# Expert tiles of a routed feed-forward: weights as the stationary side, fetched per tile by a register-addressed DMA

## What was changed

The roles in a tile's first product are exchanged. The two matrices (128 x 512) of the tile's expert are brought from DRAM to one of four fixed buffers by a DMA whose source address is in a register of SyncE. Four matmuls load 128 columns of them each and move the 128 tokens, so the results stand with the hidden features on the partitions. The silu and the product keep that form, and the down product uses `hids` directly; the two transposes and the copy to `hTs` are gone. Four PSUM banks take the first product where two did, and `hids` has three buffers. TensorE still takes the down matrix by a register; the registers of the second half's 15 tiles are now loaded one at a time in the first 15 iterations, where one call loaded them all at iteration 8. SyncE's program mixes the weight transfers with the reads of rows and results. GpSimd's root for the next normalisation is placed two tiles earlier, VectorE's normalisation one tile earlier.

```diff
--- before.py
+++ after.py
@@ -1875,8 +1875,8 @@
         sil2 = [part(arenaB, 8576, S), part(xt_flat, 0, S), part(xt_flat, S, S)]
         xs = part(arenaB, 0, NT2, ROW)
         rows = [part(arenaB, (NT2 + 2 * TB * b) * ROW, 2, TB, ROW) for b in range(NB)]
-        xsT, hTs, sils = part(packed["dft"], 1664, 2, S), part(packed["dft"], 2688, 2, HE), part(packed["dft"], 3200, 3, HE)
-        hids = part(packed["ffn0"], 0, 2, HE)
+        xsT, sils = part(packed["dft"], 1664, 2, S), part(packed["dft"], 3200, 3, HE)
+        hids = part(packed["ffn0"], 0, 3, HE)
         ys = [part(arenaB, 6528, TILES, P), part(arenaB, NT2 * ROW, TILES, P)]
         home = sb("home", P, NB, 16, dt=U32)
         back = [part(diag[:].rearrange("p i h c -> p (i h c)"), 0, 2 * TB, D), part(vfilm[:].rearrange("p b n -> p (b n)"), 0, 2 * TB, D)]
@@ -1887,10 +1887,13 @@
             return again[0], again[1] + n
 
         rows_ready = (heads_ready, NB)
+        w_in = [loaded["ffn0"], loaded["l2"], (masks_loaded, 32), (bias_rows, 48 + 16 * NB)]
+        wtile = [part(tmp2[:].rearrange("p t d -> p (t d)"), 0, 2 * HE), part(tmp2[:].rearrange("p t d -> p (t d)"), 2 * HE, 2 * HE),
+                 part(packed["dft"], 0, 2 * HE), part(packed["dft"], 2 * HE, 2 * HE)]
         oh_clear, oh_ready, rank_mm, slot_ready, woff_ready = (x2_ready, NB), (em_ready, NT), (am_mm, NT), (w_ready, NT // 2), (xk_ready, NT)
-        xs_turned, tile_up, tile_turned, tile_down = (film_mm, 2 * NT), (sc_mm, 4 * NT), (sc_turned, 4 * NT), (pv_mm, 2 * NT)
+        xs_turned, tile_up, tile_down = (film_mm, 2 * NT), (sc_mm, 4 * NT), (pv_mm, 2 * NT)
         xsT_ready, tile_silu, ys_ready = (amT_ready, NT), (sc_exp, 4 * NT), (film_ready, NT)
-        tile_hid, tile_hT = (sc_max, 4 * NT), (pT_dve, 2 * NT)
+        tile_hid = (sc_max, 4 * NT)
         xs_in = [loaded["ctx"], loaded["rows"], loaded["s4"], loaded["dft"]]
         ys_out = [sem(f"ys_out{b}") for b in range(NB)]
         back_in = [loaded["head0"], loaded["cols"]]
@@ -1969,28 +1972,31 @@
                     ins.then_inc(down_mm, 1)
             return off
 
-        def pe_offsets(pe, b):
+        def pe_offsets(pe, b, j0=0, j1=TILES):
 
             pe.wait_ge(*past(woff_ready, b + 1))
-            return nc.values_load_multi_w_load_instructions(woff[0:1, b, 0:TILES], engines=(mybir.EngineType.PE,), min_val=0, max_val=(NE - 1) * WE,
+            return nc.values_load_multi_w_load_instructions(woff[0:1, b, j0:j1], engines=(mybir.EngineType.PE,), min_val=0, max_val=(NE - 1) * WE,
                                                             skip_runtime_bounds_check_because="WE times a count of at most NE - 1 comparisons that hold")[1]
 
         def pe_tiles(pe, off):
 
             for i in range(NT2 + 2):
-                if i == 2 * len(TILE_GROUPS):
-                    off.extend(pe_offsets(pe, 1))
+                if i < TILES:
+                    off.extend(pe_offsets(pe, 1, i, i + 1))
                 if i < NT2:
                     g = OF2[i]
                     i0 = GROUPS2[g][0]
                     if i == i0:
                         pe.wait_ge(*past(xsT_ready, g + 1))
-                    if i < 2:
+                    if i < 4:
                         pe.wait_ge(hid_ready, NSTEP)
                     else:
-                        pe.wait_ge(*past(tile_hid, i - 1))
-                    nc.tensor.matmul(bank[i % 2][:], xsT[:, g % 2, (i - i0) * P:(i - i0 + 1) * P], V["moe"][:, bass.ds(off[i], 2 * HE)],
-                                     start=True, stop=True).then_inc(tile_up[0], 1)
+                        pe.wait_ge(*past(tile_hid, i - 3))
+                    pe.wait_ge(*past(w_in[i % 4], 16 * (i // 4 + 1)))
+                    for c in range(4):
+                        ins = nc.tensor.matmul(bank[i % 4][:, c * P:(c + 1) * P], wtile[i % 4][:, c * P:(c + 1) * P],
+                                               xsT[:, g % 2, (i - i0) * P:(i - i0 + 1) * P], start=True, stop=True)
+                    ins.then_inc(tile_up[0], 1)
                     if i == i0 + 1 and g + 1 < NG2:
                         pe_turn_tiles(pe, g + 1)
                     if i == NT2 - 3:
@@ -2000,21 +2006,15 @@
                     pe_scores3(pe, 0, i - NT2)
                 t = i - 2
                 if t >= 0:
-                    pe.wait_ge(*past(tile_hT, t + 1))
+                    pe.wait_ge(*past(tile_hid, t + 1))
                     if t < 2:
                         pe.wait_ge(moe_added, len(SHARED) - 1 + t)
                     else:
                         pe.wait_ge(*past(ys_ready, t - 1))
                     for c in range(2):
-                        ins = nc.tensor.matmul(bank[4 + t % 2][:, 0:P], hTs[:, t % 2, c * P:(c + 1) * P],
+                        ins = nc.tensor.matmul(bank[4 + t % 2][:, 0:P], hids[:, t % 3, c * P:(c + 1) * P],
                                                V["moe"][:, 2 * HE + c * P:NE * WE][:, bass.ds(off[t], P)], start=(c == 0), stop=(c == 1))
                     ins.then_inc(tile_down[0], 1)
-                t = i - 1
-                if 0 <= t < NT2:
-                    pe.wait_ge(*past(tile_hid, t + 1))
-                    for c in range(2):
-                        ins = nc.tensor.transpose(bank[2 + t % 2][:, c * P:(c + 1) * P], hids[:, t % 2, c * P:(c + 1) * P], ident)
-                    ins.then_inc(tile_turned[0], 1)
 
         def act_rows(act, b):
 
@@ -2061,7 +2061,7 @@
                     act.wait_ge(*past(tile_up, i + 1))
                     if i >= 3:
                         act.wait_ge(*past(tile_hid, i - 2))
-                    nc.scalar.activation(sils[:, i % 3, :], bank[i % 2][:, 0:HE], ACT.Silu).then_inc(tile_silu[0], 1)
+                    nc.scalar.activation(sils[:, i % 3, :], bank[i % 4][:, 0:HE], ACT.Silu).then_inc(tile_silu[0], 1)
                     if i - 1 in FIRST2 and OF2[i] + 1 < NG2:
                         act_xsT(act, OF2[i] + 1)
                 if i == NT2 - 2:
@@ -2095,22 +2095,47 @@
             nc.gpsimd.indirect_dma_start(out=A[f"ys_scratch{b}"], out_offset=bass.IndirectOffsetOnAxis(ap=home[:, b, j:j + 1], axis=0),
                                          in_=ys[b][:, j, :], in_offset=None).then_inc(ys_out[b], 16)
 
+        def sync_weights(sp, i0, i1):
+
+            for i in range(i0, i1):
+                b, j = i // TILES, i % TILES
+                if j == 0:
+                    sp.wait_ge(*past(woff_ready, b + 1))
+                at = nc.values_load_multi_w_load_instructions(woff[0:1, b, j:j + 1], engines=(mybir.EngineType.SP,), min_val=0, max_val=(NE - 1) * WE,
+                                                              skip_runtime_bounds_check_because="WE times a count of at most NE - 1 comparisons that hold")[1][0]
+                if i >= 4:
+                    sp.wait_ge(*past(tile_up, i - 3))
+                sp.dma_start(wtile[i % 4], A["moe"][:, bass.ds(at, 2 * HE)]).then_inc(w_in[i % 4][0], 16)
+
+        def sync_rows_in(sp, b):
+
+            sp.wait_ge(scattered[b], 16 * 2 * TB)
+            if b:
+                for g in range(len(TILE_GROUPS)):
+                    sp.wait_ge(*past(xs_in[g], 16))
+            for g, (i0, i1) in enumerate(TILE_GROUPS):
+                sp.dma_start(xs[:, b * TILES + i0:b * TILES + i1, :], A[f"xs_scratch{b}"][i0 * P:i1 * P, :].rearrange("(j p) d -> p j d", p=P)
+                             ).then_inc(xs_in[g][0], 16)
+
+        def sync_back(sp, b):
+
+            sp.wait_ge(ys_out[b], 16 * TILES)
+            for k in range(2):
+                sp.dma_start(back[b][:, k * TB:(k + 1) * TB, :], A[f"ys_scratch{b}"][k * S:(k + 1) * S, :].rearrange("(q p) d -> p q d", p=P)
+                             ).then_inc(back_in[b][0], 16)
+
         def sync_tiles(sp):
 
             sp.wait_ge(pv2_mm, NT)
-            for b in range(NB):
-                sp.wait_ge(scattered[b], 16 * 2 * TB)
-                if b:
-                    for g in range(len(TILE_GROUPS)):
-                        sp.wait_ge(*past(xs_in[g], 16))
-                for g, (i0, i1) in enumerate(TILE_GROUPS):
-                    sp.dma_start(xs[:, b * TILES + i0:b * TILES + i1, :], A[f"xs_scratch{b}"][i0 * P:i1 * P, :].rearrange("(j p) d -> p j d", p=P)
-                                 ).then_inc(xs_in[g][0], 16)
-            for b in range(NB):
-                sp.wait_ge(ys_out[b], 16 * TILES)
-                for k in range(2):
-                    sp.dma_start(back[b][:, k * TB:(k + 1) * TB, :], A[f"ys_scratch{b}"][k * S:(k + 1) * S, :].rearrange("(q p) d -> p q d", p=P)
-                                 ).then_inc(back_in[b][0], 16)
+            sp.wait_ge(bias_rows, 48 + 16 * NB)
+            sync_weights(sp, 0, 4)
+            sync_rows_in(sp, 0)
+            sync_weights(sp, 4, 10)
+            sync_rows_in(sp, 1)
+            sync_weights(sp, 10, 24)
+            sync_back(sp, 0)
+            sync_weights(sp, 24, NT2)
+            sync_back(sp, 1)
 
         def vec_route_scores(dve, st, b):
```

(22 more changed lines are left out.)

## The computation

```python
def _ffn(x, w1, w2, w3):                      # w1, w3: (256, 128), w2: (128, 256)
    return silu(x @ w1.T) * (x @ w3.T) @ w2.T
shared = sum(_ffn(xf, sw1[i], sw2[i], sw3[i]) for i in range(2))
logits = xf @ router_w.T + expert_bias        # (1024, 8)
rw, sel = top_k(logits, 2)
rw = softmax(rw)
combine = einsum('tk,tke->te', rw, onehot(sel))
for e in range(8):
    out = out + combine[:, e, None] * _ffn(xf, w1[e], w2[e], w3[e])
out = out + shared
```

## The kernel as it stood

| what | value |
|---|---|
| median of 3 runs | 530.29 us (529.65 to 531.14) |
| the profiled execution's own time | 529.56 us |
| its span in the profile | 527.7 us |
| mean granted TensorE clock | 0.935 |
| busy: TensorE matmul, weight load, VectorE, ScalarE, GpSimd | 87%, 61%, 71%, 53%, 41% |
| chain that ended last: PE, DVE, POOL, ACT, issue, DMA | 64%, 13%, 11%, 5%, 4%, 2% |

### Profiler output for the unedited kernel

How to read it: one execution, slowest core, us unless ns; L and a number is a source line. 1 busy time by engine, 2 the same in 40 slices (tenths; PEclk the granted TensorE clock), 3 DMA queues, 4 the chain that set the end, 5 groups by cost and what they waited for, 6 DMA issues and landing times.

```text
span 527.7 us, 9443 instructions
## 1 busy us (share of the span) xinstructions
PE 457.0 (87%) x3051; PEld 319.8 (61%) x3051; DVE 374.4 (71%) x1359; ACT 280.5 (53%) x890; POOL 214.2 (41%) x242
## 2 busy tenths in 40 slices
PE   3970589999988899998798989998999999799776
PEld 2420489899653476667555645776665665387745
DVE  3799988946567276784567868888564466888576
ACT  2698467630422576661334634664334556888353
POOL 4999996030122720000220363211656566423242
PEclk9665569999999999999969999999999999899999
DMA  7207000000438000000001140000134121100001
GB/s 262 80 1 311 2 2 2 2 1 1 159 111 356 1 2 1 2 1 2 1 0 34 42 119 0 1 2 1 41 108 124 38 81 37 40 2 0 2 0 41
DMA packets 16215, 26.56 MB, mean 50 GB/s; under 512 B 2148, under 2 KB 13604, under 8 KB 15623
## 3 DMA queue, kind: packets, MB, share of 16 engines
q1 hardware_dynamic: 14694, 22.93, 12.6%
q0 software_dynamic: 1472, 3.03, 1.7%
HBM read 21.14 MB, written 6.81 MB: 53 GB/s over the span
## 4 chain that ended last, share of the span: by engine, by line
PE 64%; DVE 13%; POOL 11%; ACT 5%; issue 4%; DMA 2%; SPq 0%; ACTq 0%; DVEq 0%; POOLq 0%
PE bank L1992 5%; PE bank L270 3%; PE bank L1055 3%; PE bank L2366 3%; PE bank L792 3%; PE bank L1101 3%; PE bank L1082 3%; PE bank L2009 3%; PE bank L2332 2%; PE bank L706 2%; PE bank L1725 2%; DVE arenaB L440 2%; PE bank L263 2%; PE bank L1698 2%; PE bank L874 1%
## 5 line engine op out<-in xcount | busy, mean ns | idle before, releaser
L270 PE MATMUL bank<-in_ctx 128*128 128x512 f32 (+2 forms) x130 | 43.1, 461 | 0.0
L219 POOL TENSOR_SCALAR rtmp<-mv 128x4 f32<-128x4 f32 x12 | 3.0, 253 | 96.3 <-DVE mv L198 77.7
L2095 POOL DMA_INDIRECT ys_scratch<-arenaB,home x30 | 28.9, 964 | 19.0 <-ACT arenaB L2054 17.6
L1992 PE MATMUL bank<-arenaA,in_dft 128*128 x60 | 30.6, 594 | 1.2 <-issue 1.2
L2409 ACT ACTIVATE arenaB<-bank,arenaB 128x77 f32<-128x77 f32 x88 | 27.2, 356 | 5.5 <-DVE arenaB L2446 5.5
L270 PEld LDWEIGHTS bank<-in_ctx 128*128 128x128 f32 x130 | 21.2, 195 | 14.6 <-issue 13.7
L1112 DVE TENSOR_REDUCE nmax<-bank 128x1 f32<-128x512 f32 x32 | 20.5, 684 | 13.2 <-PE bank L1055 13.2
L2215 DVE TENSOR_TENSOR in_ffn<-in_dft,bank 128x256 f32<-128x256 f32 x30 | 12.6, 420 | 22.4 <-ACT in_dft L2064 22.1
L440 DVE MATCH_REPLACE8 arenaB<-arenaB 128x77 f32<-128x77 f32 x128 | 26.8, 222 | 0.0
L2009 PEld LDWEIGHTS bank<-arenaA,in_dft 128*128 128x128 f32 x120 | 15.7, 190 | 13.8 <-issue 13.7
L1165 ACT ACTIVATE arenaB<-bank,nmax 128x512 f32<-128x512 f32 x32 | 21.7, 683 | 4.3 <-DVE nmax L1112 2.6
(11 more groups left out here) (511 smaller groups left out, 1374.3 us busy)
## 6 DMA issues: line engine op xcount, KB each, us to landing
arenaA<-in_moe_dram SPq DMA_DIRECT2D x1, 3840.0 KB, 11.7
in_dft<-in_dft_dram SPq DMA_DIRECT2D x1, 2048.0 KB, 7.6
in_dft<-in_head_dram SPq DMA_DIRECT2D x1, 2048.0 KB, 7.4
arenaA<-in_l_dram SPq DMA_DIRECT2D x1, 2048.0 KB, 16.0
xs_scratch<-in_spare_dram SPq DMA_DIRECT2D x2, 975.0 KB
arenaB<-xs_scratch SPq DMA_DIRECT2D x6, 260.0 KB, 3.4
vw_scratch<-in_dft SPq DMA_DIRECT2D x32, 38.5 KB
arenaB<-vw_scratch SPq DMA_DIRECT2D x2, 576.0 KB, 4.8
```

The lines of the kernel that those rows point to most:

```text
L270: nc.tensor.matmul(bank[into][:, 0:width], ident, packed["ctx"][:, 0:width], start=True, stop=True)
L1992: nc.tensor.matmul(bank[i % 2][:], xsT[:, g % 2, (i - i0) * P:(i - i0 + 1) * P], V["moe"][:, bass.ds(off[i], 2 * HE)], start=True, stop=Tr ...
L2095: nc.gpsimd.indirect_dma_start(out=A[f"ys_scratch{b}"], out_offset=bass.IndirectOffsetOnAxis(ap=home[:, b, j:j + 1], axis=0), in_=ys[b][:, ...
```

## Expected

The prediction took the expert tiles' chain of waits to run almost wholly on TensorE, at 1.53 us a tile. Its terms, -5.7 - 1.1 - 3 + 4.5 + 1.3 = -4.0 us, gave 526.3 us, range 519.5 to 535.

## On the chip

The kernel needs nearly the same time, 0.49% less.

| what | before | changed |
|---|---|---|
| median | 530.0 us | 527.44 us (522.67 to 529.5 over 16 runs) |
| ratio to the kernel before | 1 | 0.9951, 95% interval 0.9933 to 0.9969 |
| span of the profiled execution | 527.7 us | 524.5 us |

The kernel is 2.6 us faster, 0.5% of its time. First the stage of the expert tiles, in windows of the changed kernel's span. The columns are the stretch and its length, then busy time of PE, PEld, DVE, ACT and POOL with instruction counts, the granted TensorE clock, the DMA share and GB/s.

What follows compares the result with a forecast made beforehand.

Steps and rivals of the forecast that it cites:

- The first product costs 0.89 us, the transposes go, 5.7 us over 30 tiles.: Expert tiles on TensorE: eight matmul records take 0.89 us, transposes vanish, 1.34 us a tile, saving 5.7 us.
- Fifteen single register loads cost 0.3 us each, 4.5 us.: Between TensorE's matmuls: 15 single loads, partly hidden behind queued work, add 0.3 us each, 4.5 us.
- The burst cost 1.1 us.: TensorE in the expert tiles: the burst of 15 register loads cost 1.1 us of issue and is gone.
- The wait for the normalisation was 4.4 us, and 3 us of it go.: TensorE, 433.25 to 437.70 us: the wait for the first half's normalisation was 4.4 us; asking earlier saves 3 us.
- The weights just fit; waits of 1.3 us.: DMA of 256 KB a tile: four buffers just suffice; sharing the queue with rows and read-back adds about 1.3 us.
- What follows the tiles waits for their last result, so the gain arrives whole.: After the expert tiles: later work waits for the last tile's result, so the whole 4.0 us saving should arrive.
- The slower case: Expert tiles: single loads cost 1.1 us each, 16.5 us, and SyncE feeds late; about 538 us, chance of slower 0.24.
- the sum of -4.0: Expert tiles, all terms together: -5.7 - 1.1 - 3 + 4.5 + 1.3 us.

## Review

### Why the total was close while its terms were not

The prediction was 526.3 us, 4.0 less than before; 2.6 less were measured. The main cause of the measured gain is not the one that the change is named after. The kernel before with only the register loads spread out and the first half's normalisation asked for earlier took 526.01 us, 0.9949 of the time (0.9918 to 0.9980). The whole change measured 0.9951. The exchange of roles without these two took 1.0023 (0.9991 to 1.0055). These two small moves take away the two pauses of TensorE in the tiles of the kernel before, 1.2 us at the burst of register loads and 0.9 us at the normalisation, and with them the slower matmuls behind each: the tiles took 51.9 us on TensorE in place of 55.0, without a gap. The register loads alone gave 0.9967 (0.9945 to 0.9989). The exchange of roles frees TensorE of another 6.3 us of work (from 51.9 us busy in the tiles to 45.6), and loses most of it again: 3.7 us in pauses for the weights, and 1.2 us in GpSimd's queue at the end. With the weight transfers left out the kernel took 521.26 us, 0.9859 (0.9821 to 0.9896).

- **"The first product costs 0.89 us, the transposes go, 5.7 us over 30 tiles."** The price per tile was right: the trace shows 0.89 and 0.45 us, 1.34 a tile. TensorE's busy time in the stage fell by 7.0 us (52.76 to 45.78), more than the sum said. About 0.8 us of it belongs to the two small moves, with which the kernel before was busy for 51.9 us; the rest is above 5.7 because the down product of some of the old tiles took 0.53 us and not 0.45.
- **"Fifteen single register loads cost 0.3 us each, 4.5 us."** Wrong, and the largest error. They cost nothing: 0.31 us for each load of one register, behind queued matmuls; no pause of TensorE stands at any of them. Nor does the kernel before with single loads pause there; it took 0.9967 of the time. I had bounded one load by the 1.1 us of "issue" in the chain; the trace's own row for the line of the load has 1.74 us for fifteen, 0.12 us for each register.
- **"The burst cost 1.1 us."** Nearly right. TensorE paused 1.2 us there, and the chain shows a little less because it left TensorE for ScalarE and VectorE just before. But that price belongs to the old order of work: in the changed kernel with the burst and the old places of root and normalisation put back, TensorE was idle for only 0.2 us at the burst.
- **"The wait for the normalisation was 4.4 us, and 3 us of it go."** Misread. I took the gap between two TensorE pieces of the chain as idle time, but the chain had gone over to other engines while TensorE worked on. TensorE's own rows of the kernel before, with the idle time in brackets:

```profile
433.29 1.02 PE L1992 MATMUL bank<-arenaA,in_dft 128*128 x2
434.15 0.64 PE L2009 MATMUL bank<-arenaA,in_dft 128*128 x4
434.62 0.38 PE L2016 MATMUL bank<-in_ctx,in_ffn 128*128 128x128 f32 x2
434.84 1.02 PE L1992 MATMUL bank<-arenaA,in_dft 128*128 x2
436.72 1.31 PE L263 MATMUL bank<-in_ctx,xn 128*128 128x128 f32 x4 [0.86 <-DVE xn L233]
```

  The wait was 0.9 us, and the four records behind it took 1.31 us where they took 0.60 with no wait ahead of them. Both went: asking for the normalisation earlier, on top of the single register loads, took 1.9 us off the tiles on TensorE, not 3. In the time of the whole kernel these 1.9 us are not shown: the ratio fell by 0.0018, within the intervals.
- **"The weights just fit; waits of 1.3 us."** Mis-sized. One pause of 3.3 us at tile 10 and one of 0.5 at tile 24. The transfers of 256 KB landed in 3.3 to 3.5 us in the median, as the 3.4 us of similar reads said. But tile 10's was issued some 3 us after its buffer came free (near 400.3, at the end of tile 6's product), because the wait for the second half's scatter, four reads and a register load stood ahead of it in SyncE's program, and it took 4.73 us behind the 1 MB of the reads. With the transfers of tiles 10 and 11 put ahead of the reads the pause moved to tile 12 (2.7 us, 0.9930 of the time); with the reads spread between the transfers the longest pause was 1.8 us (0.9914). With no transfers at all the kernel took 521.26 us, 0.9859; the feeding costs 4.9 us in all.
- **"What follows the tiles waits for their last result, so the gain arrives whole."** Not whole. Of 5.7 us on TensorE 4.5 reached the last scatter home. GpSimd's 1.26 us for each scatter is well below the old 1.53 us of a tile, but nearly the new 1.34. So behind the root for the next normalisation (432.01 to 433.37) it no longer catches up: it sends scatters back to back to the end, and the last one leaves 2.1 us after TensorE is done, 0.9 us in the kernel before.
- **The slower case** put single loads at 1.1 us each and had SyncE feed too slowly throughout. Neither happened: SyncE's loads took 0.27 us each, and outside the two pauses the tiles ran at 1.34 us.

The errors offset one another: 4.5 us of cost that did not exist and 0.6 us too little for the products, against 1.1 us too much for the normalisation, 2.5 us of pauses too few and 1.2 us lost in GpSimd's queue. With them the sum of -4.0 becomes -4.3 us, and the stage up to the last scatter home got 4.5 us shorter. That the total came near is luck: the errors have different causes and happened to cancel.

The medians and the traces agree to about 2 us only. The stage of the changed kernel, up to the last scatter home, is 4.5 us shorter in the profiled executions, the median fell by 2.6; where the other 1.9 us went is open. With the two small moves alone the stage is 3.1 us shorter and the median fell by 4.0. What the exchange of roles adds on top of them is thus between nothing (medians) and 1.4 us (stages), and these runs don't settle it further.

On the register loads, the Trainium skill ("DMA: Bandwidth & Descriptors", section "Latency and other measured facts") gives a `tensor_load` floor of about 600 ns. This trace differs: 0.31 us on TensorE and 0.27 on SyncE, and the measurement decides. The same page of the Trainium skill (section "Queues, rings and completion order") says that each DMA engine consumes the descriptors of a ring in order. The pause that moved from tile 10 to tile 12 with the place of the row reads agrees with that: the first transfer behind them landed after 4.73 us in the one kernel and after 5.73 us in the other, against medians of 3.3 to 3.5.

### What to carry to other kernels

When a change brings small moves along with its main idea, time them alone: here two moves of a few lines gave 0.9949 by themselves, and the rewrite about nothing on top. A gap between two pieces of one engine in a chain of waits is not idle time of that engine; read it from the engine's own rows. A queue that feeds each step should not stand behind a wait for something else in the same program: here one such wait and 1 MB of reads behind it cost a pause of 3.3 us. Moving two transfers ahead of both only moved the pause, and spreading the reads between the transfers brought it down to 1.8 us.

### What was not expected of the hardware

- A pause can cost twice. In the changed kernel the clock stayed at its full level, 1.00 of 2.4 GHz, after a pause of 3.3 us; with the exchange of roles alone, without the two small moves, it was granted at 0.50 and 0.52, about the 1.2 GHz level, soon after a pause of 3.8 us and again after one of 1.3 us, and eight records of a product took 1.91 us in place of 1.06. Each is one profiled execution.
- The code that runs from 260 to 290 us is the same in all kernels, yet its clock is not. There the profiled execution of the changed kernel was granted 0.83 in the mean, that of the kernel before with the two small moves alone 1.00. The second half's last row scatter started at 397.7 and 393.3 us in these two. Their profiled spans are 4.1 us apart (524.5 and 520.4 us), and their ratios to the kernel before are 0.9951 and 0.9949; stage lengths and medians of many runs were needed.

```profile
260.00:290.00 30.00, 26.32 (x119) 15.21 (x119) 23.83 (x85) 10.52 (x27) 5.38 (x7) 0.83 0.04 11
```

```profile
260.00:290.00 30.00, 23.01 (x131) 14.73 (x130) 22.81 (x78) 13.26 (x33) 4.24 (x6) 1.00 0.06 16
```

The first is the changed kernel, the second the kernel before with the two small moves alone.
